# Row maxima turned and sent in halves of 512 queries, through the score banks

## The chip, the cores and the metric

The kernel runs on one core of a Trainium2 chip. The metric is the device time of one execution in microseconds (us). TensorE (PE) does matrix products and writes only into the eight PSUM banks; VectorE (DVE) and ScalarE (ACT) read PSUM; GpSimd (POOL) doesn't; SyncE (SP) issues the DMAs. Each engine runs its own instructions in order and waits on semaphores.

## The reference

One transformer block over x of 4 batches, 1024 positions and 128 features, all in float32: a causal attention with 16 heads of 8 features, a feed-forward part with 8 experts of which 2 are chosen, a second attention without a mask, and the same feed-forward part again.

```python
x = x + attn_a(layernorm(x))     # causal, rotary
x = x + ffn(layernorm(x))
x = x + attn_b(layernorm(x))     # all keys
x = x + ffn(layernorm(x))
# in both attentions, per batch and head:
att = softmax(q @ k.T * scale); y = att @ v
# heads side by side, then y @ w_out
```

## The kernel before

The program has six stages one after the other: projection `pa`, causal attention `aa`, feed-forward `fa`, projection `pb`, full attention `ab`, feed-forward `fb`. The change touches `attend`, the two attention stages.

An attention stage goes through 16 quads (four heads each, four quads per batch). For a quad it computes scores twice. First with queries on the partitions, in coarse bf16, only for the row maxima: a **max unit** is one PE product of 128 queries by up to 512 keys into one of three banks of `psA` (L1219; L1213 adds the mask), and one DVE reduction that frees the bank (L1150, or L1145 with the mask). There are 64 units per quad in the full attention and 40 in the causal one. When a quad's last unit is done, DVE reduces the two halves to `neg_max` (L1157), POOL splits it into three bf16 parts (L1036 to L1044), PE turns them (step `turn_max`, L1227) into a `psA` bank, DVE copies them out (L1160), and SP sends them through DRAM into rows of `Q` (L1008, L1012), so that the exact scores come out with the maximum taken off.

Second, the exact scores with keys on the partitions: a **group** is one block of 128 keys by 512 queries (16 groups per quad in `ab`; 10 in `aa`, of uneven size). A group's scores of four heads go into four banks of `psB`, two heads at a time (L1266), ACT takes the exponentials into `weights` (L1115), and two groups later PE multiplies them with the values into the one bank `psO` (step `weigh`, L1288). After the last group of a half of 512 queries ACT copies `psO` to `out_T` (L1094), PE turns it with four transposes into a `psA` bank (step `turn_out`, L1234), and DVE takes reciprocals of the sums (L1167) and multiplies (L1169). Per batch the result is turned again and projected, also through `psA` (`turn_batch`, `project`).

The order is written out by `quad_steps`: a list of steps for one quad, which every engine walks through. It spreads the max units of the next quads between the groups of this one; `lead` says how far ahead. `first_steps` is what runs before the first group: 82 max units and one `turn_max` in `ab`, 56 units in `aa`. Before a stage's first round the maxima run alone; its last groups have no maxima beside them.

In `aa` POOL also masks the diagonal blocks (L1062), and `weigh` waits for that. The banks of `psA` are counted anew in each `Round`; `freed` gives what PE waits for:

```python
if at >= MAX_SLOTS:
    return b * self.per_round + (self.base + at + 1 - MAX_SLOTS)
return b * self.per_round + self.base if self.base else None
```

So the first three uses after a batch's first quad wait until every earlier use is read. The loads of the Q and K of the quad after the next (L203, L192) are issued by SP at the start of a round.

## Time and profile before

| | |
|---|---|
| three runs | 1640.55, 1641.11, 1645.43 us; median 1641.11 |
| profiled execution | 1641.11 us, span of its trace 1639.4 us |
| busy share of the span | PE 93%, DVE 84%, ACT 69%, POOL 15% |
| row-maximum reductions, `ab` | 1024 of DVE, 631.8 us busy |
| exponentials, `ab` | 1024 of ACT, 527.8 us busy, 131.7 us idle before them |
| DMA | 65.56 MB, mean 40 GB/s |

The busy time of PE counts modelled ends of pipelined products, so a full PE row doesn't say that PE is at its limit; the distances between the starts of its instructions say more. An engine's idle time counts only where the others wait for it.

### The profile page before, as it was taken

To read this page: it belongs to the slowest core of one execution; us is meant where nothing else is said; L and a number is where in the kernel's file an instruction comes from. 1 tells how busy PE (TensorE), PEld (TensorE's weight loads), DVE (VectorE), ACT (ScalarE), POOL (GpSimd) and SP (SyncE) were. 2 spreads that over 40 slices of the span, in tenths; PEclk is the share of its full clock that TensorE was granted. 3 is DMA by queue.
4 is the path that set the end of the run, shared out by engine and by line. 5 is a ranking of instruction groups with operands and counts; after the bars stand their busy time and mean duration, and the time that the engine had idled before them with its cause. 6 is when DMAs were issued, how large, how long until landed. Compare 5 with 4: busy or idle time off the path is not lost. (4 is left out here: it accounts for less than half of the span.)

```text
span 1639.4 us, 33327 instructions
## 1 busy us (share of the span) xinstructions
PE 1524.8 (93%) x11648; PEld 641.0 (39%) x11648; DVE 1380.0 (84%) x3454; ACT 1131.0 (69%) x2232; POOL 248.5 (15%) x401
## 2 busy tenths in 40 slices
PE   5599999999999899975999999999999999998998
PEld 3233344343343367641133333333333333323766
DVE  6798988888988178885999999999999999933787
ACT  4517766767767777753088887888778877887776
POOL 5702222222212211142020000000000000001110
PEclk9859999999999999986599999999999999999999
DMA  5521111111110000038601111111211112000000
GB/s 155 141 79 32 46 47 33 60 33 57 37 49 14 2 2 0 0 58 136 151 2 31 31 31 31 31 32 32 31 31 32 31 31 31 2 3 1 14 19 20
DMA packets 100994, 65.56 MB, mean 40 GB/s; under 512 B 62744, under 2 KB 85656, under 8 KB 100848
## 3 DMA queue, kind: packets, MB, share of 16 engines
q1 hardware_dynamic: 100848, 63.66, 17.4%
q8 instruction: 85, 1.39, 0.4%
q14 instruction: 61, 0.50, 0.1%
HBM read 46.06 MB, written 17.56 MB: 39 GB/s over the span
## 5 line engine op out<-in xcount | busy, mean ns | idle before, releaser
L1150 DVE TENSOR_REDUCE ab_maxima<-ab_psA 128x1 f32<-128x512 f32 x1024 | 631.8, 683 | 7.5 <-PE ab_psA L1219 6.8
L1115 ACT ACTIVATE ab_weights<-ab_psB 128x512 f32<-128x512 f32 x1024 | 527.8, 604 | 131.7 <-PE ab_psB L1266 131.6
L1115 ACT ACTIVATE aa_weights<-aa_psB 128x512 f32<-128x512 f32 (+1 forms) x640 | 303.1, 562 | 127.5 <-PE aa_psB L1266 127.0
L1219 PE MATMUL ab_psA<-K,Q 64*128 64x512 bf16 x1024 | 271.1, 403 | 16.7 <-DVE ab_maxima L1124 13.8
L1266 PE MATMUL ab_psB<-Q,K 64*128 64x512 bf16 x2048 | 274.7, 377 | 0.6
L1288 PE MATMUL ab_psO<-ab_weights,ab_values 128*9 128x512 f32 x2048 | 267.8, 595 | 0.4 <-ACT ab_weights L1115 0.4
L1150 DVE TENSOR_REDUCE aa_maxima<-aa_psA 128x1 f32<-128x512 f32 (+2 forms) x384 | 222.9, 639 | 30.9 <-PE aa_psA L1219 30.7
L1219 PEld LDWEIGHTS ab_psA<-K,Q 64*128 64x128 bf16 x1024 | 77.4, 94 | 303.4 <-DVE ab_maxima L1150 260.8
L1219 PE MATMUL aa_psA<-K,Q 64*128 64x512 bf16 (+3 forms) x768 | 181.6, 345 | 8.2 <-DVE aa_maxima L1145 6.0
L1266 PE MATMUL aa_psB<-Q,K 64*128 64x512 bf16 (+3 forms) x1536 | 175.4, 326 | 0.2
L1288 PE MATMUL aa_psO<-aa_weights,aa_values 128*9 128x512 f32 (+3 forms) x1536 | 154.5, 489 | 14.1 <-ACT aa_weights L1115 12.0
L1145 DVE CUSTOM_DVE_ANT_0 aa_psA<-aa_psA,mask_row 128x384 f32<-128x384 f32 (+1 forms) x256 | 152.2, 653 | 3.5 <-PE aa_psA L1219 3.4
L1266 PEld LDWEIGHTS ab_psB<-Q,K 64*128 64x128 bf16 x2048 | 112.2, 94 | 95.9 <-ACT ab_weights L1115 22.3
L1062 POOL TENSOR_SCALAR_AFFINE_SELECT aa_weights<-aa_weights 128x512 f32<-128x512 f32 x128 | 79.7, 634 | 300.3 <-ACT aa_weights L1115 300.3
L1219 PEld LDWEIGHTS aa_psA<-K,Q 64*128 64x128 bf16 x768 | 60.0, 96 | 113.9 <-DVE aa_maxima L1145 49.7
L1266 PEld LDWEIGHTS aa_psB<-Q,K 64*128 64x128 bf16 x1536 | 83.9, 95 | 44.8 <-ACT aa_weights L1115 10.7
L673 DVE SCALAR_TENSOR_TENSOR X<-fb_psY,fb_weight,X 128x128 f32 (+1 forms) x256 | 72.1, 345 | 20.3 <-PE fb_psY L707 18.8
L673 DVE SCALAR_TENSOR_TENSOR X<-fa_psY,fa_weight,X 128x128 f32 (+1 forms) x256 | 72.1, 344 | 20.0 <-PE fa_psY L707 18.7
L707 PEld LDWEIGHTS fa_psY<-w_sb,fa_hidden 128*128 128x128 f32 x512 | 65.6, 191 | 37.9 <-DVE X L673 16.1
L707 PEld LDWEIGHTS fb_psY<-w_sb,fb_hidden 128*128 128x128 f32 x512 | 65.7, 191 | 37.6 <-DVE X L673 16.1
L1036 POOL CAST ab_max_parts<-ab_neg_max 128x32 bf16<-128x32 f32 x16 | 3.4, 210 | 480.9 <-DVE ab_neg_max L1157 480.9
L134 POOL TENSOR_TENSOR xn<-X,mv 128x512 f32<-128x512 f32 x32 | 36.8, 1151 | 229.4 <-DVE mv L112 229.2
(153 smaller groups left out, 1491.8 us busy)
## 6 DMA issues: line engine op xcount, KB each, us to landing
Q<-q_parts_b SPq DMA_DIRECT2D x288, 32.0 KB
K<-k_parts_b SPq DMA_DIRECT2D x288, 32.0 KB
Q<-q_parts_a SPq DMA_DIRECT2D x64, 96.0 KB
K<-k_parts_a SPq DMA_DIRECT2D x64, 96.0 KB
q_parts_a<-qk_split SPq DMA_DIRECT2D x24, 128.0 KB, 2.4
k_parts_a<-qk_split SPq DMA_DIRECT2D x24, 128.0 KB, 2.4
q_parts_b<-qk_split SPq DMA_DIRECT2D x24, 128.0 KB, 2.8
k_parts_b<-qk_split SPq DMA_DIRECT2D x24, 128.0 KB, 3.2
```

The costliest lines, as they stand in the source:

```text
L134: pool.tensor_tensor(xn[:, p, :].rearrange("p (u c) -> p u c", c=C), x, mv[:, p, :, 0].unsqueeze(2).broadcast_to([P, CT, C]), ALU.subtract ...
L673: dve.scalar_tensor_tensor(x, psY[:, e % YS, flat(u)], weight[:, k % 2, u, e:e + 1], x, ALU.mult, ALU.add).then_inc(added, 1)
L707: mm = pe.matmul(psY[:, n % YS, flat(u)], hidden[:, n % HS, flat(u)], W["w2"][:, n % E, :], start=True, stop=True)
L1036: pool.tensor_copy(max_parts[:, s, 0, :], neg_max[:, s, :]).then_inc(max_step, 1)
L1062: pool.affine_select(out=w, in_=w, pattern=[[0, QUAD], [1, P]], compare_op=ALU.is_ge, fill=0.0, base=0, channel_multiplier=-1).then_inc(ma ...
L1115: act.activation(weights[:, weight_slot(b, r, unit), 0:n], psB[:, unit % SCORE_SLOTS, 0:n], ACT.Exp, scale=SCALE).then_inc(exp_done, 1)
L1145: dve.tensor_tensor_reduce(bank[:, 0:n], bank[:, 0:n], mask_row[:, CHUNK - n:CHUNK], 1.0, NEG, ALU.add, ALU.max, maxima[:, s, j * KB + qt, ...
L1150: dve.tensor_reduce(maxima[:, s].rearrange("p (j t) h -> p j t h", t=KB)[:, j:j + pairs, qt, half:half + 1], bank[:, 0:pairs * n].rearrang ...
L1219: mm = pe.matmul(bank[:, xx * n:(xx + 1) * n], span(Q[q], 0, e, x + xx, P * qt, P), span(K[q], 0, e, x + xx, CHUNK * half, n), start=xx == ...
L1266: mm = pe.matmul(psB[:, (unit + e) % SCORE_SLOTS, at:at + CHUNK - n0], span(K[q], n, e, x, P * kb, P), span(Q[q], n, e, x, CHUNK * h + n0, ...
L1288: mm = pe.matmul(psO[32 * j:32 * j + VW, n0:CHUNK], values[:, (r - back) % 2, QUAD * kb + j if causal else KB * j + kb, :], weights[:, uni ...
```

## The change

Both kinds of turn leave the `psA` banks. `turn_max` is done twice per quad, after the maxima of each half of 512 queries, and `turn_out` as before twice; both now take the next bank of `psB` in a common count (`ScoreBanks`), and ACT reads them: `copy_maxima` (48 partitions by 128) and `copy_turned` (144 numbers per partition into a new buffer `out_y`). DVE takes the reciprocals once per half batch (step `normalise`, 64 numbers per partition) and POOL multiplies. The rows of each half have a semaphore of their own, so scores of the first half need only the first. `lead` falls from 0.38 to 0.12 (causal) and from 0.28 to -0.22 (full). The `psA` banks are counted through all rounds, without a restart. SP issues the loads of a quad behind the rows' transfers, and the reordering of X for `ab` behind the first quad's second rows.

```diff
-USES = ("max", "turn_max", "turn_out", "turn_batch", "project")
+USES = ("max", "turn_batch", "project")
+TURNS = ("turn_max", "turn_out")
...
-    lead = 0.38 if causal else 0.28
+LEAD = {True: 0.12, False: -0.22}
+TURN_BEHIND = 2
...
+        if last and g == half + 4:
+            steps.append(("normalise", 0))
+        if project and g == 4:
+            steps.append(("normalise", 1))
+        if project and g in (6, 7):
+            steps.append(("turn_batch", g - 6))
+        if project and g in (8, 9):
+            steps.append(("project", g - 8))
+        steps += [("turn_max", by, h) for h, (by, place) in enumerate(turns) if place == g and by <= ahead]
...
-    def slot(self, r, use):
-        return (self.start[r] + use) % MAX_SLOTS
...
+    def slot(self, b, r, use):
+        return self.ready(b, r, use) % MAX_SLOTS
...
+class ScoreBanks:
...
+        for quad, plan in enumerate(rounds):
+            unit = 0
+            for step in plan:
+                if step[0] == "scores":
+                    for _ in range(2):
+                        self.scores[quad, unit] = at
+                        at, unit = at + 1, unit + 1
+                if step[0] == "turn_max":
+                    self.maxima[quad + step[1], step[2]] = at
+                    at += 1
+                if step[0] == "turn_out":
+                    self.outputs[quad - step[2], step[1]] = at
+                    at += 1
...
+        def bank_free(at):
+
+            return at + 1
...
-                        if rnd.freed(b, r, use) is not None:
-
-                            pe.wait_ge(a_free, rnd.freed(b, r, use))
-                        bank = psA[:, rnd.slot(r, use), :]
+                        if rnd.ready(b, r, use) >= MAX_SLOTS:
+
+                            pe.wait_ge(a_free, rnd.ready(b, r, use + 1 - MAX_SLOTS))
+                        bank = psA[:, rnd.slot(b, r, use), :]
...
+            def copy_maxima(quad, h):
+
+                at = banks.maxima[quad, h]
+                act.wait_ge(b_ready, bank_free(at))
+                act.copy(max_rows[0:PARTS * QUAD * CT, quad % 2, h, :],
+                         psB[0:PARTS * QUAD * CT, at % SCORE_SLOTS, 0:P // 2].bitcast(BF16)).then_inc(b_read, 1)
...
+                act.copy(out_y[:, CT * h:CT * (h + 1), QUAD * q:QUAD * (q + 1), :],
+                         psB[:, at % SCORE_SLOTS, :].rearrange("p (t j w) -> p t j w", t=CT, j=QUAD)[:, :, :, 0:VW]
+                         ).then_inc(b_read, 1)
...
+                pool.tensor_tensor(
+                    out_n[:, CT * h:CT * (h + 1), :].rearrange("p t (j d) -> p t j d", d=D),
+                    out_y[:, CT * h:CT * (h + 1), :, 0:D],
+                    inverse[:, CT * h:CT * (h + 1), :].unsqueeze(3).broadcast_to([P, CT, HEADS, D]),
+                    ALU.mult).then_inc(normalised, 1)
...
-                        dve.tensor_copy(max_rows[0:PARTS * QUAD * KB, (r + step[1]) % 2, :],
-                                        bank[0:PARTS * QUAD * KB, 0:P // 2].bitcast(BF16)).then_inc(a_free, 1)
-                    elif kind == "turn_out":
-
-                        _, h, back = step
-                        q = (r - back) % QUADS
-                        y = bank.rearrange("p (t j w) -> p t j w", t=CT, j=QUAD)
-                        dve.reciprocal(inverse[:, h, :, :], y[:, :, :, D]).then_inc(inverted, 1)
...
+                        pe.wait_ge(b_read, bank_free(at))
                         for u in range(CT):
-                            mm = pe.transpose(bank[:, flat(u)], out_T[:, h, flat(u)], ident)
-                        mm.then_inc(a_ready, 1)
-                        out_use = use
+                            mm = pe.transpose(psB[:, at % SCORE_SLOTS, flat(u)], out_T[:, h, flat(u)], ident)
+                        mm.then_inc(b_ready, 1)
...
-                        if unit == 0:
-
-                            pe.wait_ge(rows_loaded, b * (32 * QUADS) + 32 * (r + 1))
+                        if unit in (0, QUAD * G_HALF):
+
+                            pe.wait_ge(rows_loaded[h], 32 * (b * QUADS + r + 1))
...
+                        if (by, h) == (0, 0 if rnd is first else 1) and exists(rnd, r, 2):
+                            load(*batch_quad(b, r + 2))
+                        if rnd is first and (by, h) == (0, 1) and x_dram is not None:
+                            turn_x()
```

The order of PE at the start of the full attention, before the change. `psA` products of K and Q are max units, the line into 96x128 is `turn_max`, `psB` products are scores (eight for two heads), `psO` products are `weigh`:

```order
L1219 MATMUL ab_psA<-K,Q 128x512 x68
L1227 MATMUL ab_psA<-ident_bf,ab_max_parts 96x128
L1219 MATMUL ab_psA<-K,Q 128x512 x16
L1266 MATMUL ab_psB<-Q,K 128x512 x8
L1219 MATMUL ab_psA<-K,Q 128x512 x4
```

The same place after the change:

```order
L1314 MATMUL ab_psA<-K,Q 128x512 x36
L1325 MATMUL ab_psB<-ident_bf,ab_max_parts 48x128
L1314 MATMUL ab_psA<-K,Q 128x512 x16
L1365 MATMUL ab_psB<-Q,K 128x512 x8
L1314 MATMUL ab_psA<-K,Q 128x512 x4
```

The first scores stand behind 52 units instead of 84, and the turn behind 36 instead of 68.

The order of DVE in one round of the full attention before the change; between the reductions stand the copy of the turned maxima and, twice, a reciprocal and a product:

```order
L1150 TENSOR_REDUCE ab_maxima<-ab_psA 128x1 x6
L1157 TENSOR_REDUCE ab_neg_max<-ab_maxima 128x32
L1150 TENSOR_REDUCE ab_maxima<-ab_psA 128x1 x6
L1160 COPY ab_max_rows<-ab_psA 96x128
L1150 TENSOR_REDUCE ab_maxima<-ab_psA 128x1 x20
L1167 RECIPROCAL ab_inverse<-ab_psA 128x16
L1169 TENSOR_TENSOR ab_out_n<-ab_psA,ab_inverse 128x4x32
L1150 TENSOR_REDUCE ab_maxima<-ab_psA 128x1 x32
L1167 RECIPROCAL ab_inverse<-ab_psA 128x16
L1169 TENSOR_TENSOR ab_out_n<-ab_psA,ab_inverse 128x4x32
```

One round of DVE after the change, the one in which a batch's first reciprocal falls (the second comes in the round behind it):

```order
L1259 TENSOR_REDUCE ab_maxima<-ab_psA 128x1 x32
L1267 TENSOR_REDUCE ab_neg_max<-ab_maxima 128x16
L1259 TENSOR_REDUCE ab_maxima<-ab_psA 128x1 x2
L1238 RECIPROCAL ab_inverse<-ab_out_y 128x64
L1259 TENSOR_REDUCE ab_maxima<-ab_psA 128x1 x30
L1267 TENSOR_REDUCE ab_neg_max<-ab_maxima 128x16
```

The copy, the product and the reciprocals of 16 are gone from DVE; `neg_max` comes after every 32 units.

ACT in two quads of the full attention, before:

```order
L1115 ACTIVATE ab_weights<-ab_psB 128x512 x32
L1094 COPY ab_out_T<-ab_psO 128x512
L1115 ACTIVATE ab_weights<-ab_psB 128x512 x32
L1094 COPY ab_out_T<-ab_psO 128x512
L1115 ACTIVATE ab_weights<-ab_psB 128x512 x32
```

And after:

```order
L1217 ACTIVATE ab_weights<-ab_psB 128x512 x16
L1173 COPY ab_out_T<-ab_psO 128x512
L1217 ACTIVATE ab_weights<-ab_psB 128x512 x4
L1189 COPY ab_out_y<-ab_psB 128x4x36
L1217 ACTIVATE ab_weights<-ab_psB 128x512 x12
L1179 COPY ab_max_rows<-ab_psB 48x128
```

Between the exponentials of every half quad ACT now has two more copies, each behind a turn of PE and ahead of the next group's exponentials.

## Rows read from the trace of the kernel before

**Rows 1.** Waits of the whole execution: engine, line, waited for; us, times, longest.

```profile
ACT L1115 <- PE ab_psB L1266: 54.0, 1, 54.0
ACT L1115 <- PE aa_psB L1266: 37.8, 1, 37.8
```

**Rows 2.** Timeline of DVE, start of `ab`: start, us, instruction, count, idle before.

```profile
770.63 38.36 DVE L1150 TENSOR_REDUCE ab_maxima<-ab_psA 128x1 f32<-128x512 f32 x64 [0.77 <-PE ab_psA L1219]
...
811.55 0.21 DVE L1160 COPY ab_max_rows<-ab_psA 96x128 bf16<-96x128 bf16 x1
811.74 9.66 DVE L1150 TENSOR_REDUCE ab_maxima<-ab_psA 128x1 f32<-128x512 f32 x16
```

**Rows 3.** Timeline of PE, the first scores of `ab`.

```profile
819.76 2.21 PE L1266 MATMUL ab_psB<-Q,K 64*128 64x512 bf16 x8
```

**Rows 4.** Timeline of ACT in the last quad of `ab`, two groups.

```profile
1467.73 4.02 ACT L1115 ACTIVATE ab_weights<-ab_psB 128x512 f32<-128x512 f32 x8 [0.31 <-PE ab_psB L1266]
```

**Rows 5.** Timeline of DVE before the first scores of `aa`.

```profile
110.45 0.73 DVE L1145 CUSTOM_DVE_ANT_0 aa_psA<-aa_psA,mask_row 128x512 f32<-128x512 f32 x1
...
113.04 3.14 DVE L1150 TENSOR_REDUCE aa_maxima<-aa_psA 128x1 f32<-128x512 f32 x6
```

**Rows 6.** Windows of one quad each: stretch, length, busy time of each engine, clock.

```profile
863.31:904.90 41.59, 41.59 (x333) 13.37 (x330) 40.75 (x71) 33.85 (x66) 1.33 (x5) 1.00 0.13 30
286.61:313.89 27.28, 26.15 (x269) 10.83 (x267) 24.48 (x64) 19.90 (x42) 6.26 (x13) 1.00 0.16 47
513.81:539.24 25.43, 23.35 (x231) 8.59 (x227) 15.14 (x38) 19.76 (x43) 6.26 (x13) 1.00 0.01 3
```

**Rows 7.** Timeline of PE around a `turn_out` of `ab`.

```profile
1080.23 0.66 PE L1234 MATMUL ab_psA<-ident,ab_out_T 128*128 128x128 f32 x4
1080.82 0.39 PE L1219 MATMUL ab_psA<-K,Q 64*128 64x512 bf16 x2
...
1083.46 0.39 PE L1219 MATMUL ab_psA<-K,Q 64*128 64x512 bf16 x2
```

**Rows 8.** Timeline of DVE at the same place.

```profile
1080.93 0.26 DVE L1167 RECIPROCAL ab_inverse<-ab_psA 128x16 f32<-128x16 f32 x1 [0.25 <-PE ab_psA L1234]
...
1081.43 4.94 DVE L1150 TENSOR_REDUCE ab_maxima<-ab_psA 128x1 f32<-128x512 f32 x8
```

**Rows 9.** Timeline of PE around the end of a quad's maxima and `turn_max`, `ab`.

```profile
1062.38 0.39 PE L1219 MATMUL ab_psA<-K,Q 64*128 64x512 bf16 x2
...
1064.84 0.54 PE L1219 MATMUL ab_psA<-K,Q 64*128 64x512 bf16 x2
...
1067.49 0.26 PE L1227 MATMUL ab_psA<-ident_bf,ab_max_parts 128*96 128x128 bf16 x1
1067.68 0.70 PE L1219 MATMUL ab_psA<-K,Q 64*128 64x512 bf16 x2
...
1070.36 0.39 PE L1219 MATMUL ab_psA<-K,Q 64*128 64x512 bf16 x2
```

**Rows 10.** Timeline of SP behind the same `turn_max`.

```profile
1068.09 0.32 SPq L1008 DMA_DIRECT2D max_rows_dram<-ab_max_rows  x1
1069.53 0.78 SPq L1012 DMA_DIRECT2D Q<-max_rows_dram  x2
```

**Rows 11.** View of one tensor, `max_rows_dram`: landing of its transfers.

```profile
DMA to landing us min/median/max: 1.4/1.4/5.2
```

**Rows 12.** Timeline of PE, first max unit of a batch's second quad, `ab`, `aa`.

```profile
862.39 0.39 PE L1219 MATMUL ab_psA<-K,Q 64*128 64x512 bf16 x2 [0.43 <-DVE ab_maxima L1150]
...
258.36 0.35 PE L1213 MATMUL aa_psA<-mask_bf,halves 64*128 64x256 bf16 x4 [0.86 <-DVE aa_maxima L1150]
```

**Rows 13.** Timeline of ACT: at the `turn_out` above, and four exponentials of 256 columns.

```profile
1081.74 2.06 ACT L1115 ACTIVATE ab_weights<-ab_psB 128x512 f32<-128x512 f32 x4 [0.99 <-PE ab_psB L1266]
...
124.01 1.21 ACT L1115 ACTIVATE aa_weights<-aa_psB 128x256 f32<-128x256 f32 x4 [1.25 <-PE aa_psB L1266]
```

**Rows 14.** Timelines of POOL and DVE in the first quad of `ab`.

```profile
852.30 9.91 POOL L1076 TENSOR_TENSOR X<-X,bo_sb 128x512 f32 x8
...
857.38 4.95 DVE L1150 TENSOR_REDUCE ab_maxima<-ab_psA 128x1 f32<-128x512 f32 x8 [0.19 <-PE ab_psA L1219]
```

More of the change, by code:

```diff
@@ L776, in blocks_of, with unit_starts, last_units, turn_places @@
     return blocks, at
-def quad_steps(causal, previous, project, ahead):
-    lead = 0.38 if causal else 0.28
+LEAD = {True: 0.12, False: -0.22}
+TURN_BEHIND = 2
+def unit_starts(units):
+    at = [0.0]
+    for u in units:
+        at.append(at[-1] + u[2] * u[5] + 60)
+    return [x / at[-1] for x in at]
+def last_units(units):
+    return [max(k for k, u in enumerate(units) if u[3] // CT == h) for h in range(2)]
+def turn_places(causal):
+    groups = [(h, kbs) for h in range(2) for kbs in key_blocks(causal, h)]
+    costs = [blocks_of(causal, group)[1] for group in groups]
+    units = max_units(causal)
+    places = []
+    for k in last_units(units):
+        back, place = divmod(unit_starts(units)[k] - 1 - LEAD[causal], 1)
+        g = next(g for g in range(len(groups)) if sum(costs[:g + 1]) / sum(costs) - 1e-9 > place)
+        back, g = divmod(int(back) * len(groups) + g + TURN_BEHIND, len(groups))
+        places.append((-back, g))
+    return places
+def quad_steps(causal, previous, project, ahead, last=False):
+    lead = LEAD[causal]
     groups = [(h, kbs) for h in range(2) for kbs in key_blocks(causal, h)]
@@ L794, in quad_steps @@
     units = max_units(causal)
-    at = [0.0]
-    for u in units:
-        at.append(at[-1] + u[2] * u[5] + 60)
-    at = [x / at[-1] for x in at]
-    steps, done, turn_at = [], 0.0, None
-    following = [(by, k, at[k] + by - 1 - lead) for by in (1, 2) for k in range(len(units))]
+    at = unit_starts(units)
+    steps, done = [], 0.0
+    turns = turn_places(causal)
+    following = [(by, k, at[k] + by - 1 - lead) for by in (0, 1, 2) for k in range(len(units))]
     following = [f for f in following if f[0] <= ahead and 0 <= f[2] < 1]
@@ L823, in quad_steps @@
             now.append(("max", by, k))
-            if by == 1 and k == len(units) - 1:
-                turn_at = g + 2
         steps += now[:len(now) // 2]
@@ L830, in quad_steps @@
         steps += now[len(now) // 2:]
-    assert not following and (turn_at is None or turn_at < len(groups))
+    assert not following
     return steps
 def first_steps(causal):
-    steps = [("max", 0, k) for k in range(len(max_units(causal)))]
-    started = {s[2] for s in quad_steps(causal, False, False, 1) if s[0] == "max" and s[1] == 1}
-    early = [("max", 1, k) for k in range(len(max_units(causal))) if k not in started]
-    return steps + early[:4] + [("turn_max", 0)] + early[4:]
+    units = max_units(causal)
+    started = {s[1:] for s in quad_steps(causal, False, False, 1) if s[0] == "max"}
+    steps = [("max", by, k) for by in (0, 1) for k in range(len(units))
+             if (by, k) not in started and unit_starts(units)[k] + by - 1 < LEAD[causal]]
+    for h, (by, _) in enumerate(turn_places(causal)):
+        if by:
+            last = steps.index(("max", 0, last_units(units)[h]))
+            steps.insert(min(last + 5, len(steps)), ("turn_max", 0, h))
+    return steps
 class Round:
```

191 lines of the change are left out of this document (105 added, 86 removed).

## Prediction

> **What bounds the kernel now.** I read the waits of the whole execution first, for stretches in which an engine stands still that should be busy. Two are long: ACT waits 54.0 us in one piece at the start of the full attention and 37.8 us at the start of the causal one [rows 1]. Then the timeline of those starts. In `ab` DVE reduces 64 units in 38.36 us, so 0.60 us each, copies the turned maxima (0.19 us until the next reduction) and goes on [rows 2]; PE issues the first scores at 819.76 us [rows 3]. This stretch is DVE's alone. At the other end stand groups without maxima: eight exponentials, so two groups, in 4.02 us with 0.31 us of waiting, 2.17 us a group [rows 4]. There ACT is the bound.
>
> In between the windows show quads of 41.59 us (`ab`) and 27.28 us (`aa`), PE and DVE both nearly always busy in `ab` [rows 6]. Busy shares don't decide between them, so I read the distances on PE: from one pair of max units to the next 2.46 us in a plain group [rows 9]. Four reductions at 0.60 are 2.40 us. So PE and DVE are within 3% of each other, and a group follows PE's own order of work: pair, scores, pair, `weigh`. That is the point on which the forecast turns: work taken from DVE alone gives little if the product before it stays in PE's queue.
>
> **The lead.** In `ab` the first scores move from behind 84 units to behind 52. 32 units at 0.60 us are 19.2 us, and the copy of 0.19 us leaves DVE: -19.4 us [rows 2, 3]. The units don't vanish. They go into eight groups at the far end that had none, which then last 2.46 us and not 2.17: 8 x 0.29 = +2.3 us [rows 4, 9]. In `aa` ten units leave the front: four masked ones from 110.45 to 113.04 us and the six behind them in 3.14 us [rows 5], -5.7 us. They make the last quad but one fuller. That quad has 16 units less than a full one and is 27.28 - 25.43 = 1.85 us shorter [rows 6]; ten of them back cost 10/16 of it, +1.2 us. Sum of the lead: **-21.6 us**.
>
> **The turned outputs.** Before, PE's four transposes hold up the next pair by 0.59 us (1080.23 to 1080.82) and the interval from there to the next pair is 2.64 us where 2.46 is usual [rows 7, 9]. The first part stays: the same transposes stand at the same place between `weigh` and the pair. Only the second part, 0.18 us, came from DVE's reciprocal and product, which keep its banks from coming free. DVE itself loses 0.75 us there (0.25 of waiting, then 0.50 until the next reduction at 1081.43) [rows 8], but with them gone it waits for the pair instead. Both attentions have some 28 such turns beside maxima: 56 x 0.18 = **-10.1 us**. The other end is that all of DVE's 0.75 us counts, -42 us; I stay at 0.18, as PE's distances are what the group follows.
>
> **The turned maxima.** Now the end of a quad's maxima costs 2.65 us for the group with `neg_max`, 0.19 us of PE for the transpose and 2.68 us for the group behind it: 1064.84 to 1070.36 is 5.52 us, two plain groups are 4.92, so 0.60 us [rows 9]. After, there are two ends. Each has its `neg_max` (2.65 - 2.46 = 0.19 us) and its transpose (0.19 us), but no copy on DVE: 2 x 0.38 = 0.76 us. +0.16 us x 30 quads = **+4.8 us**. The reciprocals per half batch, 16 in all, I put at a `neg_max` each: **+3.0 us**.
>
> **The restart of the banks.** The wait for every earlier use at a batch's second quad (`freed`) goes away. PE stood 0.43 us there in `ab` and 0.86 us in `aa` [rows 12], four times each: **-5.2 us**.
>
> **What should cost nothing, and its cover.** ACT gets 64 copies of maxima and 64 of outputs. The nearest rows are exponentials of 256 columns, 0.30 us each [rows 13], and the copies have 144 and 128. At a `turn_out` ACT is idle 0.99 us before the next group [rows 13], so a copy of 0.3 us lies inside it. If the copy were longer, PE's second pair of heads would wait for its bank, since that bank is the one the turn used. It issues those behind the first pair of heads, some 0.65 us after the max units at 1080.82, so near 1081.5 us; the copy can start at 1080.93, where the reciprocal stood: 0.5 us of room [rows 7, 8]. POOL gets 16 products; POOL is idle nearly everywhere, and `turn_batch` stands two groups behind. At the end of a stage the chain through ACT and POOL is longer, but the first half's projection no longer waits for the second: 0, between -1 and +2 us each. The rows' way: from the transpose (1067.49) to both loads issued 2.82 us [rows 9, 10], plus a landing of 1.4 us [rows 11], is 4.2 us, and the second half has three groups, 7.4 us, until its scores. In `aa` other units now stand beside each group. DVE's masked units made some groups longer than PE's work; they come to stand elsewhere. I can't cost that from rows: it lies between +0.5 us a quad and -0.6 us, 13 quads, and I take -2 us. The X reordering now lies under the first quad of `ab` instead of before it and may hold up that quad's second turn of maxima: 0 to +2 us, taken as +0.5.
>
> The rows show POOL adding to X for 9.91 us while DVE's eight reductions go through in 4.95 us, the usual 0.60 each [rows 14]. The Trainium skill, Perfetto Trace Analysis, Optimizing Scalar/DVE Operations, speaks against moving work from DVE to GpSimd: the two share an SBUF port, so it might not help. By that rule the products on POOL would stop DVE as if they had stayed there, which is rival 5 below; the rows do not bear it out.
>
> **Sum.** -21.6 - 10.1 + 4.8 + 3.0 - 5.2 - 2 + 0.5 = -30.6 us. The profiled execution took 1641.11 us, which is also the median of the three runs: **1610.5 us**.
>
> **Rivals.**
> 1. DVE is the true bound and PE only follows it. For it: DVE is 40.75 of 41.59 us busy [rows 6]. Against: PE's 0.59 us at the transposes remains in its queue. Half of the 0.59 us given back at 56 turns is 17 us more: 1594 us. Chance 0.12.
> 2. The steady quads gain nothing, since the bank that a turn takes from the scores costs what DVE saves. Lead and restart alone: -26.8 us, and the second turn and reciprocals +7.8: 1622 us. Chance 0.14.
> 3. Slower than before: the turn's bank is in the way of the second pair of heads. PE waits there until ACT, which works in order behind the last group's exponentials, has emptied it. There are four turns a quad, 32 quads, 128 in all; from 30.6 / 128 = 0.24 us a turn the gain is gone. That needs ACT's copy to end some 0.75 us after 1080.93. At 0.4 us a turn: 1662 us. For it: only four banks, and ACT is in order. Against: the idle 0.99 us [rows 13]. Chance 0.06.
> 4. The second half's rows come late. One landing took 5.2 us [rows 11]; with 3.8 us more the way is 8.0 of 7.4 us, and 0.6 us a quad on 32 quads is +19 us: 1630 us. Against: the median landing is 1.4 us. Chance 0.04.
> 5. POOL's work stops DVE. 16 products at 1.24 us (9.91 / 8 [rows 14]) are 20 us: 1630 us. Against: the reductions' pitch beside POOL [rows 14]. [...] Chance 0.03.
> 6. The change doesn't do what it says: the first scores don't start earlier, since they wait for their rows. 36 units and a `neg_max` end near 793 us, the rows land 4.2 us and POOL's splitting later, near 799, and the scores are due at 800.4. With a landing of 5.2 us they come 2 us late: still 1613 us, in the forecast.
>
> **How the numbers follow.** The forecast has 0.61 and by its own bounds 1600 to 1621 us. With rivals 1, 2 and half of 4 and 5 the range is **1592 to 1628 us**, some 0.85. A measurement tells 0.3%, 4.9 us, from no change. Faster by more: 0.91; within: 0.03 (between rivals 2 and 3); slower: 0.06.
>
> **What would show it.** Right: the first scores of `ab` near 800 us; quads of `ab` near 41.4 us, since two turns of outputs give back 0.36 and the second turn of maxima takes 0.16; PE still 0.59 us from transposes to pair, then 2.46 to the next; no wait of PE for rows before the ninth group, where the second half's scores begin. Wrong: a quad under 40.5 us (rival 1), PE waiting on ACT's copies (rivals 2 and 3), or on rows (rival 4).

## The result and the profile after

The changed kernel takes **1623.84 us** (median of 4 runs, 1618.81 to 1626.04), the kernel before 1643.23 us (4 runs): ratio 0.9883, 95% interval 0.9859 to 0.9908. It is 19.4 us faster; 30.6 us were forecast. The sign is right and the time lies in the stated range, but outside the forecast's own bounds of 1600 to 1621 us, and over a third of the gain is missing. The four executions took 1626.04, 1624.27, 1623.41 and 1618.81 us at mean granted clocks of 0.956, 0.958, 0.961 and 0.964. The profiled one is the slowest (1626.04 us, span 1624.3). Its stages are compared below with those of the kernel before (1641.11 us); between these two executions the gain is 15.1 us.

| from a stage's first PE instruction to the next stage's, us | before | after | difference |
|---|---|---|---|
| start and `pa` (not touched) | 82.08 | 84.52 | +2.4 |
| `aa` | 488.95 | 485.18 | -3.8 |
| `fa` | 135.97 | 137.77 | +1.8 |
| `pb` (not touched) | 62.92 | 63.43 | +0.5 |
| `ab` | 732.13 | 713.78 | -18.4 |
| `fb`, to PE's last | 132.31 | 134.55 | +2.2 |

The stretch before `aa` took 82.1 to 84.5 us in all the kernels below, none of which touches it: so much is chance. The rest is to be explained: `ab` gives nearly what was forecast, `aa` much less, and the feed-forward stages, which the change doesn't touch, are longer.

Waits of the whole execution, ACT (engine, line, waited for: us, times, longest). The long waits of [rows 1] are now broken by the copies of maxima. In `ab` the first copy ends a wait of 24.9 us; in `aa` two copies come before the first exponential, and the wait for the second is the longest, 16.7 us:

```profile
ACT aa_max_rows L1179 <- PE aa_psB L1325: 41.2, 17, 16.7
...
ACT ab_max_rows L1179 <- PE ab_psB L1325: 26.7, 7, 24.9
```

Timeline of DVE at the start of `ab` (start, us, instruction, count, idle before). Against [rows 2] 52 units stand ahead of the first groups, in two pieces with a `neg_max` of one half between them:

```profile
771.62 19.23 DVE L1259 TENSOR_REDUCE ab_maxima<-ab_psA 128x1 f32<-128x512 f32 x32 [0.77 <-PE ab_psA L1314]
790.88 0.19 DVE L1267 TENSOR_REDUCE ab_neg_max<-ab_maxima 128x16 f32<-128x32 f32 x1
790.98 12.04 DVE L1259 TENSOR_REDUCE ab_maxima<-ab_psA 128x1 f32<-128x512 f32 x20
```

Timeline of PE, the first scores ([rows 3]), then a `turn_out` ([rows 7]) and an end of maxima ([rows 9]) of one quad of `ab`:

```profile
801.39 2.21 PE L1365 MATMUL ab_psB<-Q,K 64*128 64x512 bf16 x8
...
1039.43 0.66 PE L1334 MATMUL ab_psB<-ident,ab_out_T 128*128 128x128 f32 x4
1040.02 0.39 PE L1314 MATMUL ab_psA<-K,Q 64*128 64x512 bf16 x2
...
1042.48 0.39 PE L1314 MATMUL ab_psA<-K,Q 64*128 64x512 bf16 x2
...
1044.95 0.51 PE L1314 MATMUL ab_psA<-K,Q 64*128 64x512 bf16 x2
...
1047.56 0.24 PE L1325 MATMUL ab_psB<-ident_bf,ab_max_parts 128*48 128x128 bf16 x1
1047.73 0.39 PE L1314 MATMUL ab_psA<-K,Q 64*128 64x512 bf16 x2
...
1050.19 0.39 PE L1314 MATMUL ab_psA<-K,Q 64*128 64x512 bf16 x2
```

`ab` began 0.98 us later than before (770.90 against 769.92), so 801.39 is 800.4 us on the old scale. Behind a `turn_out` the 0.59 us of the transposes stay (1039.43 to 1040.02) and the next interval is 2.46 instead of 2.64. An end of maxima adds 0.31 us (2.78 for 2.47), two of them 0.62, where the one end before added 0.60.

Timeline of ACT in the same quad ([rows 13]): the new copies stand in its gaps, and it still waits 0.53 and 0.55 us for PE behind them:

```profile
1040.12 0.28 ACT L1189 COPY ab_out_y<-ab_psB 128x144 f32<-128x144 f32 x1 [0.18 <-PE ab_psB L1334]
1040.93 2.07 ACT L1217 ACTIVATE ab_weights<-ab_psB 128x512 f32<-128x512 f32 x4 [0.53 <-PE ab_psB L1365]
...
1047.83 0.26 ACT L1179 COPY ab_max_rows<-ab_psB 48x128 bf16<-48x128 bf16 x1
1048.64 1.57 ACT L1217 ACTIVATE ab_weights<-ab_psB 128x512 f32<-128x512 f32 x3 [0.55 <-PE ab_psB L1365]
```

Windows of one quad each (stretch, length; busy time of PE, PEld, DVE, ACT, POOL; clock, DMA share, GB/s): two of `ab`, a plain one of `aa` and the last but one of `aa`, beside [rows 6]:

```profile
844.42:885.69 41.27, 41.27 (x334) 14.02 (x331) 39.77 (x67) 34.73 (x70) 11.91 (x17) 1.00 0.18 31
282.24:309.58 27.34, 26.54 (x269) 11.35 (x267) 23.82 (x59) 20.95 (x46) 6.99 (x17) 1.00 0.16 46
509.47:535.89 26.42, 25.60 (x246) 9.57 (x243) 20.48 (x50) 20.88 (x46) 6.98 (x17) 1.00 0.02 4
1396.78:1438.06 41.28, 41.28 (x334) 14.02 (x331) 39.78 (x67) 34.73 (x71) 2.04 (x9) 1.00 0.01 3
```

A plain quad of `ab` is 0.32 us shorter, though DVE has 0.98 us less to do in it; one of `aa` is 0.07 us longer, though DVE has 0.66 us less to do. In the first `ab` quad shown POOL is busy 11.91 us with the additions to X, in the other 2.04; both take the same time.

Timeline of the end of `ab`, all engines:

```profile
1475.74 0.59 ACT L1173 COPY ab_out_T<-ab_psO 128x512 f32<-128x512 f32 x1 [1.17 <-PE ab_psO L1387]
1476.34 1.28 ACT L119 ACT_TABLE_LOAD   x1
...
1476.38 0.66 PE L1334 MATMUL ab_psB<-ident,ab_out_T 128*128 128x128 f32 x4 [0.71 <-ACT ab_out_T L1173]
...
1477.75 0.26 ACT L1189 COPY ab_out_y<-ab_psB 128x144 f32<-128x144 f32 x1
1478.04 0.55 DVE L1238 RECIPROCAL ab_inverse<-ab_out_y 128x64 f32<-128x64 f32 x1 [14.41 <-ACT ab_out_y L1189]
...
1478.68 1.07 POOL L1118 TENSOR_TENSOR ab_out_n<-ab_out_y,ab_inverse 128x512 f32<-128x512 f32 x1 [15.35 <-DVE ab_inverse L1238]
...
1479.90 0.63 PE L1340 MATMUL ab_psA<-ident,ab_out_n 128*128 128x128 f32 x4 [2.42 <-POOL ab_out_n L1118]
1480.36 3.13 PE L1347 MATMUL ab_psA<-wb,ab_out_nT 128*128 128x128 f32 x16
```

The transposes are done near 1477.0, but ACT loads the square root's table for the next layer norm until 1477.62 and takes the root; only then comes the copy, then a reciprocal of 64 columns, then POOL's product. PE stands idle 2.42 us; the projections of both halves (L1347) come behind that. From the last exponential's start to the next stage's first PE instruction it is 10.7 us in both attentions, 8.6 before (the expectations below count from that exponential's end, 0.6 us less on both sides).

Windows of the changed kernel, PE's clock at that stage change and over `fb`:

```profile
1481.00:1491.20 10.20, 8.33 (x28) 6.08 (x28) 4.10 (x25) 2.67 (x4) 0.96 (x1) 0.50 0.01 2
1484.68:1619.24 134.56, 130.91 (x736) 92.83 (x736) 104.30 (x506) 96.86 (x166) 14.59 (x14) 0.98 0.06 14
```

For 10.2 us the granted clock is 0.50, so 1.2 GHz in place of 2.4. In the kernel before `fb` ran at 1.00 in its whole length.

The low clock lies partly in the end of the attention. In the kernel with the old order of units, one of the experiments below, the steps of this end are the same, and it ran at 1.00. Timeline of PE there, the projections:

```profile
1488.28 2.17 PE L1349 MATMUL ab_psA<-wb,ab_out_nT 128*128 128x128 f32 x16
```

Up to these projections the two traces agree within 0.02 us; then 3.13 us stand against 2.17, and the end takes 10.72 us against 9.77. So of the 2.1 us by which the end grew (from 8.64), 1.1 are the longer chain and 0.95 the clock.

### The profile page after: what moved, and what is told of

Read it like the earlier page. It is cut to its first block and busy times, and to the rows that moved or that the text cites. A ratio compares the mean times of both kernels' runs of the same rounds, so it can differ in the third digit from the quotient of the medians.

```text
span 1624.3 us, 33833 instructions
## 1 busy us (share of the span) xinstructions
PE 1519.5 (94%) x11680; PEld 664.9 (41%) x11680; DVE 1357.3 (84%) x3342; ACT 1163.1 (72%) x2360; POOL 287.2 (18%) x545
## 5 line engine op out<-in xcount | busy, mean ns | idle before, releaser
L1259 DVE TENSOR_REDUCE aa_maxima<-aa_psA 128x1 f32<-128x512 f32 (+2 forms) x384 | 226.3, 640 | 48.9 <-PE aa_psA L1314 47.8
L1314 PE MATMUL ab_psA<-K,Q 64*128 64x512 bf16 x1024 | 252.2, 396 | 14.8 <-DVE ab_maxima L1226 12.4
L1365 PE MATMUL aa_psB<-Q,K 64*128 64x512 bf16 (+3 forms) x1536 | 171.4, 326 | 0.1
L1365 PEld LDWEIGHTS ab_psB<-Q,K 64*128 64x128 bf16 x2048 | 119.8, 94 | 82.2 <-ACT ab_weights L1217 14.2
L1101 POOL CAST ab_max_parts<-ab_neg_max 128x16 bf16<-128x16 f32 x32 | 6.3, 198 | 616.4 <-DVE ab_neg_max L1267 616.4
L707 PE MATMUL fa_psY<-w_sb,fa_hidden 128*128 128x128 f32 x512 | 69.0, 278 | 2.9 <-ACT fa_hidden L585 2.9
```

What stands on the lines that cost most here:

```text
L707: mm = pe.matmul(psY[:, n % YS, flat(u)], hidden[:, n % HS, flat(u)], W["w2"][:, n % E, :], start=True, stop=True)
L1101: pool.tensor_copy(max_parts[:, s, h, 0, :], neg_max[:, s, h, :]).then_inc(max_step, 1)
L1259: dve.tensor_reduce(maxima[:, s].rearrange("p (j t) h -> p j t h", t=KB)[:, j:j + pairs, qt, half:half + 1], bank[:, 0:pairs * n].rearrang ...
L1314: mm = pe.matmul(bank[:, xx * n:(xx + 1) * n], span(Q[q], 0, e, x + xx, P * qt, P), span(K[q], 0, e, x + xx, CHUNK * half, n), start=xx == ...
L1365: mm = pe.matmul(psB[:, slot, at:at + CHUNK - n0], span(K[q], n, e, x, P * kb, P), span(Q[q], n, e, x, CHUNK * h + n0, CHUNK - n0), start= ...
```

## The experiments

**The restart of the banks alone**, in the kernel before:

```diff
...
-        at = self.start[r] + use
-        if at >= MAX_SLOTS:
-            return b * self.per_round + (self.base + at + 1 - MAX_SLOTS)
-        return b * self.per_round + self.base if self.base else None
+        at = self.ready(b, r, use)
+        return at + 1 - MAX_SLOTS if at >= MAX_SLOTS else None
...
```

The bank of a use is counted on in the same way (`slot`).

> The kernel before with one thing of the change: the three maxima banks are counted on from batch to batch instead of being waited empty at each batch's start. My theory: the four waits of 0.43 us in the second attention and of 0.86 us in the first disappear and nothing is late instead: the group in question 2.97 to 2.46 us, the second attention 1.7 to 2.1 us shorter, the first 2.6 to 3.4 shorter, sum about 1636 us. Rival (VectorE is behind there anyway, so that the wait only moves to the next unit): both attentions within 0.5 us of before, 1641.

Measured: 1635.49 us, ratio to before 0.9955 (0.9939 to 0.9972). `aa` 488.95 to 485.80 us, `ab` 732.13 to 730.02: -3.15 and -2.11. Timeline of PE at the place of [rows 12], where the third pair waited 0.43 us; the pairs now follow at 2.47 and 2.46 us:

```profile
855.49 0.39 PE L1217 MATMUL ab_psA<-K,Q 64*128 64x512 bf16 x2
...
857.96 0.39 PE L1217 MATMUL ab_psA<-K,Q 64*128 64x512 bf16 x2
...
860.42 0.39 PE L1217 MATMUL ab_psA<-K,Q 64*128 64x512 bf16 x2
```

The term of 5.2 us is shown in the kernel before, at 5.26.

**The lead alone**, in the changed kernel:

```diff
-LEAD = {True: 0.12, False: -0.22}
+LEAD = {True: 0.02, False: 0.06}
```

> The changed kernel with leads 0.02 (first attention) and 0.06 (second): the numbers of parted pairs stay at 10 and 0, so that this is the lead alone. My theory: the second attention runs 0.28 x 64 = 18 units more ahead of its first scores, 18 x 0.605 = 10.9 us later at the start, and gives back 1 to 1.5 in its last two quads; in the first attention 4 units fewer stand ahead (2.3 us) and 0.4 come back at the end; sum 1624 + 9.6 - 1.9 = 1632. Rival (the start is set by rows or loads and not by the number of units ahead): first exponentials of both attentions where they are in the changed kernel, 29.4 and 32.9 us behind the stages' starts, sum 1624.

Measured, one run: 1636.48 us. The first exponential of `ab` comes 43.97 us behind the stage's start instead of 32.87, +11.1; the last two quads give back 1.65. In `aa` it comes 2.04 us earlier. The lead is worth what its units cost on DVE. But plain quads of `aa` take 27.68 instead of 27.35 us: the lead also moves units between groups there.

**A shorter lead without the halves**, in the kernel before:

```diff
-    lead = 0.38 if causal else 0.28
+    lead = 0.2 if causal else 0.13
```

> The kernel before with its lead of the maxima cut to 0.20 (first attention) and 0.13 of a quad (second), about as short as its one turn of all the maxima of a quad allows: a part of the change alone, without halves, new banks or copies. My theory: the first scores of the second attention start (0.28 - 0.13) x 64 = 9.6 units x 0.605 = 5.8 us earlier and 0.5 to 1 come back at its end, in the first attention 0.18 x 40 = 7 units or 4 us less 0.7; sum 1641 - 8 = 1633 if the rows still come in time and the plain quads stay within 0.3 us. Rival (the turn of the whole quad then comes so late that TensorE waits for its rows at each quad's first scores, at 1.4 + 1.4 + 5.2 us for the way through memory): each of 30 quads 1 to 5 us longer, sum 1670 or more.

Measured, one run: 1678.30 us. Waits of PE over the whole execution:

```profile
PE ab_psB L1266 <- DMA Q<-max_rows_dram: 20.6, 16, 4.4
...
PE aa_psB L1266 <- DMA Q<-max_rows_dram: 13.1, 14, 3.0
```

My theory fell: the first exponential of `ab` moves by 0.47 us only (52.23 to 51.76), since the scores then wait for the rows; 30 such waits stand in the two attentions. So the halves make the shorter lead possible: the first half's rows leave while the second half is still being reduced.

**ACT's copies doubled**, in the changed kernel (the first copy goes to an unused buffer; the maxima likewise):

```diff
...
-                act.copy(out_y[:, CT * h:CT * (h + 1), QUAD * q:QUAD * (q + 1), :],
-                         psB[:, at % SCORE_SLOTS, :].rearrange("p (t j w) -> p t j w", t=CT, j=QUAD)[:, :, :, 0:VW]
-                         ).then_inc(b_read, 1)
+                for to in (out_again, out_y):
+                    c = act.copy(to[:, CT * h:CT * (h + 1), QUAD * q:QUAD * (q + 1), :],
+                                 psB[:, at % SCORE_SLOTS, :].rearrange("p (t j w) -> p t j w", t=CT, j=QUAD)[:, :, :, 0:VW])
+                c.then_inc(b_read, 1)
```

> The changed kernel with each of ScalarE's new copies from the score banks (turned maxima, 32 per attention, 0.26 us; turned outputs, 32 per attention, 0.28 us) done twice, the first time into an unused buffer. My theory: the copies lie in gaps of ScalarE, and a score bank comes back in time even so: plain quads of both attentions within 0.1 us of 27.35 and 41.27, total within 1.5 us of the changed kernel plus 0.6 for the two copies in the tails, which lie on the path. Rival (the bank of the turn makes the matmul engine wait for the copy): each of the 128 copies' second half is on the path, 128 x 0.27 = 35 us more, about 2.2 us in each plain quad.

Measured, one run: 1623.89 us. Plain quads, windows as above:

```profile
280.43:307.77 27.34, 26.70 (x269) 11.41 (x267) 23.89 (x59) 21.61 (x50) 6.96 (x17) 1.00 0.15 46
1053.75:1095.04 41.29, 41.29 (x334) 14.27 (x331) 39.78 (x67) 35.41 (x75) 2.02 (x9) 1.00 0.20 31
```

The plain quads grow by 0.02 us at most. The ends of the stages grow by 0.65 us each, the last quads of `aa` by 0.2 us together and that of `ab` by 0.35. A turn's bank would bear a copy twice as long: rival 3 is out.

**Pairs kept together in `aa`**, in the changed kernel:

```diff
-    following = [(by, k, at[k] + by - 1 - lead) for by in (0, 1, 2) for k in range(len(units))]
+    following = [(by, k, at[k - k % 2] + by - 1 - lead) for by in (0, 1, 2) for k in range(len(units))]
...
-        steps += now[:len(now) // 2]
+        cut = len(now) // 4 * 2
+        steps += now[:cut]
```

> The changed kernel with the maxima units of the first attention kept in pairs: unit 2m works on the lower half of TensorE's rows and unit 2m+1 on the upper half, and both now get the due time of the first, and a group's list is cut at a whole pair. Before the change 8 of 20 pairs of a quad were parted by a scores or a weigh step, after it 10; here none. The second attention is as it was (none parted). My theory: two neighbours on different halves run together and a parted pair costs TensorE about 0.2 us (512 columns) or 0.15 (384, 256), so that a plain quad of the first attention falls from 27.35 to about 25.5 us, the stage by some 25 us, the sum to about 1599. Rival (VectorE, busy 23.8 us of a plain quad, or the order of long and short units sets the quad, and the lost gain is not in the pairs): 27.0 to 27.35 us, sum 1619 to 1624.

Measured: 1628.62 us, 0.9930 (0.9910 to 0.9950). The plain quad is longer, 27.86 us, not shorter.

**Pairs parted in `ab`**, in the changed kernel:

```diff
-LEAD = {True: 0.12, False: -0.22}
+LEAD = {True: 0.11, False: -0.18}
```

> The changed kernel with leads 0.11 (first attention) and -0.18 (second) in place of 0.12 and -0.22. That parts 7 pairs instead of 10 in a quad of the first attention, and all 32 instead of none in a quad of the second. My theory (a parted pair costs TensorE 0.2 us): a plain quad of the second attention grows from 41.27 by 32 x 0.2 = 6.4 to about 47.5 us, one of the first falls from 27.35 to about 26.8; the shift of the lead alone is worth 0.04 x 64 units x 0.6 = 1.5 us at the second attention's start. Sum about 1624 + 100 + 1.5 - 7 = 1718. Rival (pairs don't matter, the group's work sets its time): quads as in the changed kernel within 0.2 us, sum 1625.

Measured, one run: 1626.09 us. Windows of a plain quad of `aa` and of `ab`:

```profile
281.05:308.60 27.55, 25.93 (x269) 10.92 (x267) 24.07 (x59) 20.75 (x47) 6.91 (x17) 1.00 0.15 46
1058.20:1099.49 41.29, 41.29 (x334) 13.49 (x331) 39.78 (x67) 34.72 (x71) 2.02 (x9) 1.00 0.17 31
```

32 parted pairs cost the quad of `ab` 0.02 us. The theory of the pairs fell twice.

**Units shared out evenly in `aa`**, in the changed kernel; `turn_places` and `quad_steps` use `work` for their `costs`:

```diff
+def work(causal):
...
+    return [costs[g] + costs[g - LATE] + (320 if g in (2, half + 2) else 0) for g in range(len(groups))]
```

> The changed kernel with one thing altered: in the first attention the maxima units of the quads behind it are shared out over the ten groups by the columns of a group's scores and of its weigh step together (plus 320 for a group with turned outputs) and not by its score columns alone. Units in a group then: 3 4 5 4 3 5 4 4 4 4, where the changed kernel has 5 4 2 5 4 4 5 4 2 5. The second attention is as it was. My theory (three banks of maxima carry no unit over, so each group takes the longer of TensorE's work and VectorE's: groups with five units wait for VectorE, those with two leave it idle, 3.4 us of a plain quad): the plain quad falls from 27.35 to between 26.0 and 26.6 us, the stage by 10 to 18 us, the sum to 1606 to 1614. Rival (the sum of TensorE's own work sets the quad, in whatever order): 27.2 to 27.5 us, sum 1622 to 1625.

Measured: 1629.68 us, 0.9922 (0.9905 to 0.9938). Window of a plain quad:

```profile
284.92:312.90 27.98, 26.74 (x268) 10.81 (x267) 24.06 (x59) 20.68 (x48) 6.85 (x17) 1.00 0.15 45
```

The even spread is the worst of all orders tried. My second theory fell as well.

**The old order of units in `aa` with the new turns**:

```diff
-LEAD = {True: 0.12, False: -0.22}
+LEAD = {True: 0.38, False: -0.26}
...
 def turn_places(causal):
+    if causal:
+        return [(1, 3), (0, 0)]
```

> The changed kernel with the maxima units of the first attention in the groups in which the kernel before had them (lead 0.38), the two turns of maxima staying in the groups where the change put them; and, a test of its own, the lead of the second attention at -0.26 instead of -0.22. My theory for the first attention (the new turns gain what the sum said, 0.34 us on outputs less 0.16 on maxima in a quad, and the new order of units eats it): a plain quad takes 27.0 to 27.15 us, against 27.28 before and 27.35 changed, and the first exponential is back at 35.4 us behind the stage's start. Rival (the turns themselves gain nothing in this attention, whose groups wait for other things): 27.3 us or more. The second attention: its first exponential 0.04 x 64 = 2.6 units or 1.5 us earlier than 32.87 us, its quads unchanged at 41.27; a rival there is that the rows of the first half come late, which would lengthen its quads by 1 us or more. Sum by my theories 1624 + 6.0 - 3.5 - 2 - 1.5 = 1623, by the first rival 1627.

Measured: 1632.03 us, 0.9937 (0.9916 to 0.9958). Waits of PE in `aa`:

```profile
PE aa_psO L1389 <- ACT aa_weights L1219: 10.6, 17, 0.9
PE aa_psA L1310 <- DMA K<-k_parts_a: 8.5, 9, 2.0
```

Many quads are disturbed: their units now stand ahead of the landing of K, whose loads the change hung behind a `turn_max`. A quad that doesn't wait for them takes 27.16 us:

```profile
290.27:317.43 27.16, 26.11 (x269) 10.79 (x269) 23.59 (x60) 20.84 (x47) 6.98 (x17) 1.00 0.15 46
1063.87:1105.13 41.26, 41.26 (x334) 13.48 (x331) 39.74 (x67) 34.73 (x70) 2.04 (x9) 1.00 0.19 31
```

So with the old order the turns gain 0.12 us a quad (27.28 to 27.16), and the new order takes 0.19 us back (27.16 to 27.35). That rests on this one undisturbed quad; the stage as a whole, 496.2 us, can't show it. The lead of -0.26 in `ab` gives 1.2 us at its start (31.67 for 32.87) at no cost in its quads.

**PE kept busy at the stages' ends**: 12 transposes of the identity into an unused bank.

```diff
+                        if rnd is end and step[1]:
+                            spare = (banks.outputs[b * QUADS + QUADS - 1, 1] + 1) % SCORE_SLOTS
+                            for n in range(FILL):
+                                pe.transpose(psB[:, spare, flat(n % CT)], ident, ident)
                         pe.wait_ge(normalised, 2 * b + step[1] + 1)
```

> The changed kernel with 12 extra transposes of the identity into an unused score bank, in the wait of the matmul engine for the last product of each attention (2.9 us stand idle there, 12 transposes at 0.22 us are 2.6). Output unchanged. My theory: the clock of 1.2 GHz, which lasts 10.2 us from just before the end of each attention, follows from this idle stretch; filled, the clock stays at 2.4 GHz, project 1 of the tail takes 1 us instead of 2, and each feed-forward stage loses the 2.3 us that it had grown: 4 to 6 us less in all, 1618 to 1620. Rival (the clock falls at the stage change for another reason): the 10.2 us stay and the time is that of the changed kernel, 1624, or up to 1 us more per attention if the filling delays the last transposes.

Measured: 1619.34 us, 0.9863 (0.9847 to 0.9880), an interval that overlaps the changed kernel's. Window of `fb`, of this kernel and then of the one with the old order, whose stage end is the changed kernel's word for word:

```profile
1479.34:1611.18 131.84, 128.35 (x736) 91.04 (x736) 104.24 (x506) 96.74 (x166) 14.59 (x14) 1.00 0.06 15
```

```profile
1491.64:1623.44 131.80, 128.32 (x736) 91.04 (x736) 104.17 (x506) 96.74 (x166) 14.59 (x14) 1.00 0.06 15
```

Filled, `ab` hands over at 2.4 GHz and `fb` takes 131.84 us instead of 134.56. But behind `aa` the clock fell in spite of the filling, 1.4 us into `fa` (137.69 us, as changed), and in the kernel with the old order it stayed up at the end of `ab` and in `fb` without any. What the low clock costs is shown: 2.7 us of `fb` and 0.95 us in the attention's end. That the idle PE alone brings it about is not, nor that the filling holds it.

**The chain at the stages' ends, first try**: ACT's `next_root` behind `copy_turned`, the last product on DVE, and

```diff
-        last_plans[QUADS] = [("weigh", G - LATE + n, 1) for n in range(LATE)] + [
-                             ("turn_out", 1, 1), ("normalise", 1),
-                             ("turn_batch", 0), ("turn_batch", 1), ("project", 0), ("project", 1)]
+        last_plans[QUADS] = [("turn_batch", 0), ("weigh", G - 2, 1), ("project", 0), ("weigh", G - 1, 1),
+                             ("turn_out", 1, 1), ("normalise", 1), ("turn_batch", 1), ("project", 1)]
```

> The changed kernel with the chain at each attention's end shortened: ScalarE's square root for the next layer norm (and the load of its table, 1.28 us) stands behind the copy of the last turned outputs instead of ahead of it; the last product by the reciprocals is VectorE's instead of GpSimd's (1.07 us and a handover); the first half batch's transposes and projection stand ahead of the last two weigh steps. My theory: the stretch from the last exponential to the next stage's first transpose, which grew from 8.0 to 10.1 us by the change, falls to about 8.5 in both stages, and the clock of 1.2 GHz reaches less far into the feed-forward stages: 3 to 6 us less, 1618 to 1621. Rival (the chain through the last weigh step and the copies is as long anyway): 10 us as in the changed kernel, 1624.

Measured: 1625.47 us, 0.9907 (0.9891 to 0.9924). Timeline at the end of `ab`:

```profile
1472.50 1.16 PE L1348 MATMUL ab_psA<-wb,ab_out_nT 128*128 128x128 f32 x8
1473.59 1.04 PE L1388 MATMUL ab_psO<-ab_weights,ab_values 128*9 128x512 f32 x8
...
1479.27 2.04 PE L1348 MATMUL ab_psA<-wb,ab_out_nT 128*128 128x128 f32 x8 [0.88 <-DVE ab_out_nT L1273]
```

The projection that I moved ahead stands in front of the last `weigh`, which starts 1.87 us behind the last exponential's start instead of 0.67. That took what the chain had lost. The other projection runs at 1.2 GHz (2.04 us for 1.16), as both do in the changed kernel. The ends take 10.2 us in `aa` and 10.8 in `ab`.

**The chain, second try**: nothing but the first half's turn ahead of the `weigh` steps, its projection in PE's wait, and only the last quad's four heads left for the end.

```diff
+        last_plans[QUADS] = [("turn_batch", 0)] + [("weigh", G - LATE + n, 1) for n in range(LATE)] + [
+                             ("turn_out", 1, 1), ("normalise_last", 1),
+                             ("project", 0), ("turn_batch", 1), ("project", 1)]
```

> The changed kernel with the end of each attention rewritten: the square root's table is loaded behind the copy of the last turned outputs; of the last half batch only the last quad's four heads are still to be inverted and scaled there, both by VectorE (the other twelve go earlier); the first half batch is turned ahead of the last two weigh steps and projected in TensorE's wait for the last product. My theory (the stretch from the last exponential to the next stage's first transpose is the chain copy, reciprocal, product, transpose, copy, project, add, and the clock falls because TensorE stands idle in it): 10.7 us fall to 8.0 to 8.6 in both attentions, the clock of 1.2 GHz is gone or 3.4 us long, and the feed-forward stages lose 1 to 2.5 us each: sum 1615 to 1619. Rival (as the shorter chain of the run before showed, what is moved ahead is paid there, and the clock falls all the same): 10 us, sum 1623 to 1626.

Measured: 1620.11 us, 0.9864 (0.9847 to 0.9880), an interval that overlaps the changed kernel's. The ends take 8.7 and 8.8 us instead of 10.7, so 2 us each come back. About half of that is the chain (9.77 us with the changed kernel's steps at 2.4 GHz); the rest is that the clock fell later, behind the projections: 0.9 us before `fa` and 1.0 us into `fb`. `fa` and `fb` stayed at 138.1 and 134.5 us.

**Together**: that end, eight filling transposes (`fill`, four ahead of the last projection and four behind it), the layer norm's reciprocal a step earlier, and the lead of -0.26 in `ab`.

```diff
-LEAD = {True: 0.12, False: -0.22}
+LEAD = {True: 0.12, False: -0.26}
...
+                        if rnd is end and step[1]:
+                            fill(b)
                         pe.wait_ge(a_free, rnd.ready(b, r, turned[step[1]]))
...
             rounds(pe, quad)
+            fill(BATCH - 1)
```

> The changed kernel with what the runs so far gave, together: the rewritten end of each attention (with the next layer norm's reciprocal one step earlier than there, behind VectorE's copy of the last turned half batch), four extra transposes of the identity into an unused score bank in TensorE's wait ahead of the last projection and four behind it, and the lead of the second attention at -0.26. The first attention's units are in the changed kernel's order. My theory: from the last exponential to the next stage's first transpose 8.0 to 8.3 us instead of 10.7, the first exponential of the second attention 1.2 us earlier (31.7 behind the stage's start), and where the clock of 1.2 GHz doesn't reach into a feed-forward stage 1.2 us less for each 3.4 us of it: 1623.8 - 5.0 - 1.2 - (0 to 4) = 1613.6 to 1617.6 us. Rival (the clock falls at a stage change whether TensorE is filled or not): both stages show 6.8 to 10.2 us of it as in the changed kernel, and the sum is 1617 to 1619.

Measured, 5 runs: **1614.38 us**, 0.9827 (0.9811 to 0.9843), an interval clear of the changed kernel's. The ends take 7.9 us; `fa`, measured as in the table, 135.5 and `fb` 133.5. In this profile both ends and `fa` ran at 1.00, `fb` at 0.99. How much of that the filling did isn't shown, and the earlier reciprocal wasn't tried by itself. Timeline at the end of `ab`, where the copy no longer stands behind the table:

```profile
1469.31 0.28 ACT L1194 COPY ab_out_y<-ab_psB 128x144 f32<-128x144 f32 x1 [0.75 <-PE ab_psB L1356]
1469.61 1.28 ACT L119 ACT_TABLE_LOAD   x1
1469.62 0.25 DVE L1249 RECIPROCAL ab_inverse<-ab_out_y 128x16 f32<-128x16 f32 x1 [2.83 <-ACT ab_out_y L1194]
```

## Why the prediction was right, and where it was wrong

The time is in the range only because rivals 1 and 2 widened it. It lies 2 us from rival 2's 1622 us, but the steady quads of `ab` show that the way there was another, so this is chance. The forecast's chance with those of rivals 1 and 2 and half of 4 and 5 makes 0.905, where the prediction writes 0.85.

- **The bound and the lead: right.** Forecast -19.4 us at the start of `ab`, measured -19.36 (52.23 to 32.87); -5.7 in `aa`, measured -6.0; +2.3 at the end of `ab`, measured +2.7; +1.2 in `aa`, measured +1.0. First scores were due at 800.4 us and came there. The run with the lead alone and the run without halves show both parts of it.
- **The turned outputs: right in `ab`**, 0.18 us of each interval gone and PE's 0.59 left.
- **The turned maxima: too dear by 0.14 us a quad.** Two ends cost 0.62, not 0.76, against 0.60 before. **The reciprocals: too cheap.** A quad with one takes 41.67 instead of 41.27 us in `ab`, +0.4 and not +0.19: over 64 columns it runs 0.55 us. In `aa` it is +0.14.
- **The restart: right**, 5.26 of 5.2 us in the kernel before.
- **The X reordering**, taken at +0.5: the first quad of `ab` takes 40.65 us, with the restart alone 40.64. It lacks the 0.32 us that the other quads gained; whether by the reordering isn't shown.
- **The order of units in `aa`: this step failed.** "I can't cost that from rows: it lies between +0.5 us a quad and -0.6 us, 13 quads, and I take -2 us." By the one undisturbed quad of the old order it is +0.19 a quad, +2.5 us, and with turns that gain 0.12 a quad in `aa` the steady quads there end near where they were. I had taken a value on the hopeful side of a range around nothing. Which order is good isn't settled: neither whole pairs nor an even spread is, 27.35 to 27.98 us.
- **The stage ends: this step failed too.** "0, between -1 and +2 us each" came out at +2.05 and +2.08. Of that, 1.1 us each are the chain, for reasons that stand in the code. ACT's table load of 1.28 us stood ahead of a copy that the change had just put on the path, and a reciprocal and product of 16 heads instead of four on it. The cover that the prediction names, "the first half's projection no longer waits for the second", isn't there: the list has both `turn_batch` steps ahead of both projections, as before, so the first half's projection starts at 1480.36, behind PE's wait for the second half. The second try took the chain back to 8.7 and 8.8 us. The other 0.95 us each are the clock.
- **The clock at the stage ends: no term at all.** `fa` +1.8 and `fb` +2.2 us, at 1.2 GHz in their first part (`fa` at 0.99 before and 0.98 after, `fb` at 1.00 and 0.98), and the 0.95 us in each end. Why the clock falls stays open. An estimate from these rows, two ends at 0.95 us and two stages at 2.7 us, is 7.3 us, about what the fastest of the four executions lies under the profiled one (7.2); that the clock made that difference isn't shown, as only one execution was profiled.

Of the rivals, 1 is out (a plain quad of `ab` takes 41.27 us, not under 40.5), 3 by the doubled copies, 4 by the waits (PE waits for no rows in the changed kernel), and 6 by the first scores, which came when due. The steady quads gain what was said in `ab` and nothing in `aa`, so rival 2 holds for one attention, by another cause than it named.

Rival 5 is out by the two quads of `ab` above, 41.27 us beside 11.91 us of POOL and 41.28 beside 2.04. The Trainium skill, Perfetto Trace Analysis, Optimizing Scalar/DVE Operations, says that moving work between these two might not help, as they share an SBUF read port. The trace shows no loss beside these reductions (41.27 and 41.28 us). The Trainium skill, GPSIMD Engine Reference, 1. Specifications, names the contention for DVE instructions in a two-port mode or with two SBUF inputs. The reductions here have one input, from PSUM, and the same two times fit that; in which mode they run, no row tells.

In sum, for the two profiled executions: 4.5 us were lost by the order in `aa`, 4.1 at the stage ends and 4.0 in the feed-forward stages behind them; 5.9 us of this, 1.9 at the ends and the 4.0, go with the low clock. That is 12.6 us of the 30.6; 18.0 are left, and attentions and feed-forward stages of the table show 18.2 (-3.8 - 18.4 + 1.8 + 2.2), since the smaller misses nearly cancel.

## What to carry to other kernels

A start where one engine works alone is costed unit by unit and holds; a steady stretch where two engines are within a few per cent must be costed in the order of the changed program, and where rows can't do that, its middle is zero, not the hopeful side. When a step moves from one engine to another, walk the queue of the new engine at the ends of its loop too: what stands ahead of it there (a table load) is on the path now. A shorter lead needs the data's way to be shorter first; halves of a message bought that here.

## What the hardware showed unexpectedly

PE's granted clock at a stage change can't be read off the program's steps there: with the same end of `ab`, `fb` ran at 0.98 in 134.56 us in one kernel and at 1.00 in 131.80 in another, whose order in `aa` and lead in `ab` differ. Its mean differs between executions of one kernel too: the changed kernel's four had 0.956 to 0.964, and the higher the clock, the shorter the time; they lie 7.2 us apart. A `fb` at 0.97 to 0.98 cost 2.7 us in each kernel that showed it. So a comparison within a few us, of kernels of this kind, needs the clock of each stage beside the time, and more than one execution.
